# A four-layer graph network on one core: degree product and result turn earlier in TensorE's order, block ends of the second layer placed by ScalarE's unit

**Trace summary.** How to read it: one execution, slowest core, us unless ns; L and a number is a source line. 1 busy time by engine, 2 the same in 40 slices (tenths; PEclk the granted TensorE clock), 3 DMA queues, 4 the chain that set the end, 5 groups by cost and what they waited for, 6 DMA issues and landing times.

```text
span 1925.4 us, 16307 instructions
## 1 busy us (share of the span) xinstructions
PE 1694.9 (88%) x5636; PEld 947.7 (49%) x5636; DVE 1321.7 (69%) x1259; ACT 1011.3 (53%) x809; POOL 300.1 (16%) x235
## 2 busy tenths in 40 slices
PE   4988999888874859888878899999899999989998
PEld 2534444444432448777767864444444444334443
DVE  4688666787876699999999912122279999933322
ACT  1588776877896677988888830000044544410000
POOL 1000000000200211111111103000001011037770
PEclk8989999999987889988999899999999999999999
DMA  9588777776662134334434349888700000069994
GB/s 307 184 273 318 240 241 260 262 262 230 218 227 89 44 131 173 139 137 144 173 132 180 137 161 313 283 279 270 233 0 0 11 0 11 11 223 359 357 366 145
DMA packets 158569, 362.06 MB, mean 188 GB/s; under 512 B 8481, under 2 KB 17569, under 8 KB 154289
## 3 DMA queue, kind: packets, MB, share of 16 engines
q1 hardware_dynamic: 112466, 276.86, 41.8%
q10 hardware_dynamic: 40176, 69.74, 10.7%
q0 software_dynamic: 5872, 14.75, 2.3%
HBM read 355.01 MB, written 6.31 MB: 188 GB/s over the span
## 4 chain that ended last, share of the span: by engine, by line
PE 51%; DVE 19%; ACT 14%; issue 13%; DMA 1%; POOL 1%; ACTq 1%; DVEq 0%; POOLq 0%
PE ps L434 22%; PE ps L421 9%; DVE work L1195 7%; PE ps L408 7%; ACT adj_ring L784 4%; PE ps L545 4%; PE ps L553 4%; DVE work_small L1012 2%; DVE work L1197 2%; ACT work_small L780 2%; ACT work L794 2%; DVE work L1043 2%; ACT work L738 2%; ACT work L780 1%; DVE adj_ring L1118 1%
## 5 line engine op out<-in xcount | busy, mean ns | idle before, releaser
L631 PE MATMUL ps<-work 128*128 128x512 f32 x512 | 267.4, 604 | 10.7 <-ACT work L862 4.8
L408 PE MATMUL ps<-adj_ring,table_a 128*128 128x512 f32 x512 | 241.3, 619 | 4.1 <-DMA adj_ring<-in_adjT 4.1
L434 PE MATMUL ps<-adj_ring,table_a 128*128 128x512 f32 x512 | 224.8, 600 | 7.0 <-ACT table_a L875 5.0
L553 PE MATMUL ps<-work,table_a 128*128 128x256 f32 x1024 | 227.9, 381 | 2.9 <-ACT table_a L706 2.9
L434 PE MATMUL ps<-adj_ring,table_b 128*128 128x512 f32 x512 | 223.5, 593 | 1.6 <-POOL work L1295 1.6
L545 PE MATMUL ps<-ident,adj_ring 128*128 128x128 f32 x1024 | 148.5, 307 | 78.8 <-ACT adj_ring L784 44.3
L553 PEld LDWEIGHTS ps<-work,table_a 128*128 128x128 f32 x1024 | 193.4, 191 | 28.5 <-ACT table_a L706 3.1
L421 PE MATMUL ps<-work,table_b 128*128 128x512 f32 x432 | 204.5, 623 | 1.4 <-DVE table_b L1025 1.4
L862 ACT ACTIVATE work<-ps 128x2048 f32<-128x2048 f32 x64 | 119.6, 1877 | 159.2 <-DVE work L1197 111.1
L545 PEld LDWEIGHTS ps<-ident,adj_ring 128*128 128x128 f32 x1024 | 133.4, 159 | 94.0 <-ACT adj_ring L784 47.0
L1265 POOL TENSOR_TENSOR small<-small,columns 128x4 f32<-128x4 f32 x16 | 56.0, 3501 | 693.8 <-DVE small L994 693.8
(11 more groups left out here) (162 smaller groups left out, 2066.8 us busy)
## 6 DMA issues: line engine op xcount, KB each, us to landing
adj_ring<-in_adjT SPq DMA_DIRECT2D x192, 1024.0 KB, 5.4
adj_ring<-in_adjT ACTq DMA_DIRECT2D x64, 1024.0 KB, 6.4
adj_ring<-in_adj SPq DMA_DIRECT2D x32, 2048.0 KB, 7.7
work<-in_inlT SPq DMA_DIRECT2D x8, 512.0 KB, 9.5
x_feat<-in_x SPq DMA_DIRECT2D x4, 512.0 KB, 7.7
f_bc<-f_row SPq DMA_DIRECT2D x1, 2048.0 KB
table_plain<-h_stage POOLq DMA_DIRECT2D x8, 256.0 KB, 4.0
table_a<-table_plain POOLq DMA_DIRECT2D x1, 2048.0 KB, 13.5
```

Of the source, the lines that this page charges most:

```text
L408: mm = nc.tensor.matmul(bank(0), Ga[:, CT * c + k, :], A[:, n % STREAMS, k * BW:(k + 1) * BW], start=False, stop=c == NC - 1 and k == CT - 1)
L434: mm = nc.tensor.matmul(acc(b), G[:, CT * c + k, :], src(c, k), start=(c == 0 and k == 0), stop=(c == NC - 1 and k == CT - 1))
L553: mm = nc.tensor.matmul(acc(g, h * 256, 256), Ga[:, j, :], src[:, j - NT // 2 * part, :], start=j == 0, stop=j == NT - 1)
L631: nc.tensor.matmul(bank(j), z_st[u], zT[:, j * BW:(j + 1) * BW], start=True, stop=False)
```

**Old kernel.**

| what | before |
|---|---|
| time, median of 3 runs | 1926.73 us (1924.85 to 1930.29) |
| profiled execution | 1927.06 us, span 1925.4 us |
| busy: PE / DVE / ACT / POOL | 1694.9 / 1321.7 / 1011.3 / 300.1 us (88% / 69% / 53% / 16%) |
| mean granted TensorE clock | 0.947 |
| stream matmuls of layer 0 (L408) | 241.3 us busy, 512 records |
| unit matmuls of layer 1 (L421) | 204.5 us busy, 432 records |

**Reference program.**

```python
h = relu(layernorm(x));  x = x + relu(concat(h, adj @ h) @ W0.T + b0)      # layer 0
h = relu(layernorm(x));  r = where(adj < 0.5 and off the diagonal, adj, 1)
S = where(mask, exp(-(1/r - 1/mu)**2 / (2*sigma**2)), 0)
x = x + S @ (h @ W1 + B)                                                   # layer 1
h = relu(layernorm(x));  x = x + softmax(masked, leaky logits f1 + f2) @ h # layer 2
h = relu(layernorm(x));  d = rsqrt(sum(adj, -1)); z = leaky(d*(adj @ (d*h)) @ W + b)
# layer 3: keep the 4 nearest z of each row, S4 = exp(-dist/2), add to adj, scaled product again
```

**Modification.** In every block `degrees` moves ahead of the next block's first stream chunk, and `turn_result0` moves from behind the second chunk to behind the first chunk and its unit. ScalarE's row normalisation of layer 0 moves forward by one unit. In the tail of layer 1 TensorE turns a block's result 5 units after the block's last unit (before: 2, and 4 for the seventh block). VectorE's own loop is counted by the unit that it squares, where it was counted by the unit 8 earlier: it copies a block's result after the unit that is 6 past the block's last, and adds it and takes its statistics after the unit that is 7 past (before: 9 and 11, by the same count). The seventh block's end moves from behind the attention's first logits into this loop.

```diff
--- before.py
+++ after.py
@@ -44,6 +44,7 @@
 PARTS = 10
 LAST_PARTS = 8
 LEAD = 8
+TURN_LAG = 5
 WIDE = 6
 AHEAD = 2
 UNITS = ([(c, i) for c in range(NC - 1) for i in range(WIDE)] + [(c, WIDE) for c in range(NC - 1)]
@@ -53,7 +54,7 @@
 BEFORE = [max((j for j in range(k) if PART_OF[j] == PART_OF[k]), default=None) for k in range(NU)]
 LAST_OF_PART0 = max(k for k in range(NU) if PART_OF[k] == 0)
 RESULT_AT = [3, 8] + [WIDE * b + PARTS - 8 for b in range(2, NB)]
-ROWS_AT = [6] + [WIDE * b + PARTS - 3 for b in range(1, NB)]
+ROWS_AT = [6] + [WIDE * b + PARTS - 4 for b in range(1, NB)]
 TURNED_AT = [7] + [WIDE * b + PARTS - 2 for b in range(1, NB)]
 LAST_OF = [max(k for k in range(NU) if UNITS[k][1] == i) for i in range(NB)]
 BESIDE = {0: 0, 1: 1, 3: 2, 4: 3, 6: 4, 7: 5}
@@ -505,6 +506,8 @@
 
             for b in range(1, NB):
                 for c in range(NC):
+                    if c == 0:
+                        degrees(b - 1)
                     stream_chunk(b, c)
                     if c == 7:
                         next_table(0, b - 1, [(epi01, W1)])
@@ -513,27 +516,22 @@
                             pe.wait_ge(f2_ok, NB)
                         kernel_unit((b - AHEAD) * WIDE + BESIDE[c])
                     if c == 0:
-                        degrees(b - 1)
-                    if c == 1:
                         turn_result0(b - 1)
                     if c == 5:
                         turn_rows(0, b - 1)
 
             first_unit = (NB - AHEAD) * WIDE
+            degrees(NB - 1)
             for k in range(first_unit, NU):
                 kernel_unit(k)
                 if k == first_unit:
-                    degrees(NB - 1)
-                if k == first_unit + 1:
                     turn_result0(NB - 1)
-                if k == first_unit + 5:
+                if k == first_unit + 4:
                     turn_rows(0, NB - 1)
-                if k == first_unit + 7:
+                if k == first_unit + 6:
                     next_table(0, NB - 1, [(epi01, W1)])
-                if k - 2 in LAST_OF[0:WIDE]:
-                    turn_result1(LAST_OF.index(k - 2))
-                if k == LAST_OF[WIDE] + 4:
-                    turn_result1(WIDE)
+                if k - TURN_LAG in LAST_OF[0:WIDE + 1]:
+                    turn_result1(LAST_OF.index(k - TURN_LAG))
 
             def turn_weights(r):
                 pe.wait_ge(p_ok, r + 1)
@@ -1089,23 +1087,19 @@
                         unit((b - AHEAD) * WIDE + BESIDE[c] + LEAD)
                 table1(b - 1)
 
-            first_unit = (NB - AHEAD) * WIDE
-            for k in range(first_unit, LAST_OF[WIDE - 1] + 3):
-                if k + LEAD < NU:
-                    unit(k + LEAD)
+            first_unit = (NB - AHEAD) * WIDE + LEAD
+            degree_out(NB - 1)
+            for k in range(first_unit, NU):
+                unit(k)
                 if k == first_unit:
-                    degree_out(NB - 1)
-                if k == first_unit + 1:
                     add_rows(0, NB - 1)
                     row_stats(0, NB - 1)
                 if k == first_unit + 6:
                     table1(NB - 1)
-                if k - 3 in LAST_OF[0:WIDE]:
-                    end_block1(LAST_OF.index(k - 3))
-                if k - 1 in LAST_OF[0:WIDE]:
-                    copy_result1(LAST_OF.index(k - 1))
-            end_block1(WIDE - 1)
-            copy_result1(WIDE)
+                if k - TURN_LAG - 2 in LAST_OF[0:WIDE + 1]:
+                    end_block1(LAST_OF.index(k - TURN_LAG - 2))
+                if k - TURN_LAG - 1 in LAST_OF[0:WIDE + 1]:
+                    copy_result1(LAST_OF.index(k - TURN_LAG - 1))
 
 
             def logits(r):
@@ -1143,7 +1137,6 @@
             for r in range(NT):
                 logits(r)
                 if r == 0:
-                    end_block1(WIDE)
                     copy_result1(NB - 1)
                 if r == 1:
                     end_block1(NB - 1)
```

**Effect.** The edit saved 3.2% of the run time.

The kernel takes 1864.47 us (median of 4 runs, 1863.21 to 1866.71) against 1925.79 us before: 61.3 us less, a ratio of 0.9679 (95% interval 0.966 to 0.9698). The prediction was 1869 us. The span of the profiled execution fell from 1925.4 to 1862.0 us.

The account below looks back on a forecast made before the run. The prediction took TensorE to set the joint stage's pace and VectorE to bound the attention. Joint stage 33, tail 20 and later wait 5 sum to 58 us, so 1926.7 - 58 = 1869 us, range 1852 to 1892.

Parts of the forecast that it names:

- the forecast of 33 us for this stage: Joint stage: nearly all of TensorE's 33.1 us wait for ScalarE's normalised rows over seven blocks comes back, about 33 us.
- The step that failed: Joint stage: VectorE's 65.4 us stand for the late degree product delays squares and rows; product one chunk and unit earlier.
- The rows forward: Joint stage: ScalarE's rows move one unit forward, 5.82 us by two units' start times, sharing in the 33 us.
- 20 us up to the first logits: Layer 1's tail: TensorE's 7.08 us stands for VectorE's late add cost 23 us in three cycles; 20 us counted back.
- The 5 us behind the first logits: After the tail: the later 5.27 us wait for TensorE's last units goes, since TensorE no longer trails.
- The way to slower: Joint stage: TensorE stands at the degree product for VectorE's adds, 54 us lost against 25 won, 1956 us; slower 0.03.
- The attention and all behind it: Attention after the tail: bound by VectorE, it simply starts earlier; no gain of its own in the sum.

**Why the prediction was right on the time and wrong in one of its causes.**

The forecast was 58 us less, 1869 us; measured were 61.3 us less, 1864.47 us. Five names recur. A turn is a transposition on TensorE. In the joint stage, where layers 0 and 1 share TensorE, the degree product is the product with ones that ends a block's row sums of `adj`, the result turn is TensorE's turn of a block's layer 0 result, and the rows are that block's normalised rows from ScalarE, which TensorE turns next. The tail is what is left of layer 1 behind the joint stage; layer 2's attention follows and begins with VectorE's logits.

**The main cause, joint stage.** TensorE waited 33.1 us in total for normalised rows that ScalarE delivered late, because VectorE, whose squares ScalarE needs, stood still in every block (65.4 us in seven stands; ScalarE waited 44.6 us for the squares). Moving the degree product and the result turn forward on TensorE, without anything else, took 33.5 us off (1894.33 for 1927.8 us), and blocks shrank from 57.5 us and more to 51.59 us. By the last degree product the whole change was some 36 us ahead, so the forecast of 33 us for this stage holds in size, but with luck, as it counted the waits for the rows alone. Of the 36 us, 32.9 lie in the five blocks from the second to the seventh row turn, which took 290.8 us before and 257.95 after; of these only 23.0 us are waits, and 9.9 us are instructions behind the waits that became faster, a term that the forecast put at nothing. Ahead of these blocks one more wait of 4.0 us went, but the first two degree products now wait 9.2 us for VectorE, where 5.5 us of waiting for ScalarE right behind them went, and 1.6 us were gained; the last 1.4 us lie behind the seventh row turn.

**The step that failed: that the degree product's place is the cause of VectorE's stand, so that the product one chunk and one unit earlier lets the squares and the rows come in time.** The row of waits showed 65.4 us at the product, and the prediction took this one place for the cause and never mentioned the result turn. With the product alone forward the kernel took 1925.22 us against 1927.75 (ratio 0.9996, 0.9984 to 1.0008): VectorE's stand fell to 19.3 us at the product and came up with 42.9 us at the add of the result, the next thing in its order that needs TensorE. With both forward the stands at these two places came to 22.5 us (20.1 at the product, 2.4 at the add), and the 33.5 us came. Neither the turn alone nor the product with the rows one unit forward, but without the turn, was run, so what these would give stays open. VectorE is held by the order of its program: with the product alone forward it stood 6.92 us at the result's add in one block, and ran nothing that stands behind the add until then. The Trainium skill, page "PSUM — Partial Sum Buffer", section "Engine vs sequencer instructions", states that the queues of ScalarE, VectorE and GpSimdE are strictly first in, first out. The stand of 6.92 us agrees with it.

**The rows forward: credited, and not needed.** The prediction gave ScalarE's rows, moved one unit forward, a part in the gain. Alone this move takes 19.2 us off (1908.61 us): the rows are then in time in all blocks but one, though ScalarE is as late as before. On top of product and turn it adds nothing that can be seen: from the first row turn to the last degree product TensorE took 331.04 us with it and 331.03 us without; and 0.9821 for product and turn, times 0.9858 for the tail alone, is 0.9682, where the whole change measured 0.9679. Two remedies for one wait do not add up.

**The tail: the size held, the mechanism was only half seen.** Forecast were 20 us up to the first logits and 5 behind them; the changes of the tail alone, with the joint stage as before, measured 27.2 us. In the trace of the whole change 19 us lie up to the first logits and 8 behind them. The prediction named TensorE's wait of 7.08 us for VectorE's late add of a block's result. What turned it into units of 13.55 us is a ring: logarithm and exponential, square, add, turn, TensorE's unit, and then the next logarithm, which waits for the buffer that TensorE's unit has freed. A second ring, 11.88 us a lap in the run that moved TensorE's turns alone, runs from the square through the add, the statistics, GpSimd and ScalarE's rows back to the square, without TensorE. With TensorE's turns moved alone the second ring took over and only 14.4 us came; with VectorE's ends (copies, adds, statistics) moved alone units took 7.6 us, and 27.1 of the 27.2 us came. The cause of the tail's gain is VectorE's order.

**The 5 us behind the first logits were sized low.** VectorE's copy of the eighth block's result lost its wait of 5.27 us, as forecast, but the seventh block's end (add and statistics) also left the stretch between the first two logits, so they start 14.06 us apart where they were 21.95 us apart: 7.9 us.

**The way to slower did show, small.** The fear was that TensorE would reach the degree product before VectorE had ended its adds. TensorE now waits for VectorE at the degree product at the first two products, 3.3 and 5.9 us, and at no later one; feared were about 7.7 us in each of seven blocks.

**The attention and all behind it** moved forward unchanged: the third logits start 63.0 us earlier and the end comes 63.4 us earlier.

**What to carry to other kernels.**

When an engine stands long at one instruction, look at what stands next in its order before you move that instruction's producer: if the next one waits for the same late engine, the stand only moves, as the degree product alone showed, with a ratio of 0.9996 where product and turn together gave 0.9821. Where units slow down to a constant period, follow the waits until they close into a ring and add up one lap, then look for the second ring behind it; the place that both pass (here VectorE's add) is the one to move. And two moves that cure the same wait are priced together, not added: the rows' move gave 19.2 us alone and nothing that could be seen on top of the 33.5 us of product and turn.

**What the runs showed of the hardware.**

TensorE's granted clock rose with its waits gone: 0.97 over a 58 us block with a wait of 4 us ahead of the row turn, and 1.00 over 52 us blocks without one. Part of the gain lies there, 9.9 us in five blocks, and the prediction had left it out of its sum: in the kernel before the eight matmul instructions of a chunk took 5.24 us behind a wait of 4.93 us, in a block with a mean clock of 0.94, against 3.60 us otherwise.

```profile
362.29 1.12 PE L459 MATMUL ps<-ident,h_stage 128*128 128x128 f32 x4 [4.93 <-ACT h_stage L706]
363.20 5.24 PE L408 MATMUL ps<-adj_ring,table_a 128*128 128x512 f32 x8
```

The same shows in the tail of the kernel before, at a granted clock of 0.71 from 566 to 648 us: a unit of TensorE behind a wait of 7.08 us and the turn took 5.56 us, 2 us more than the 3.60 us of a unit at full clock, and these 2 us stand in the lap of 13.55 us.
